# Fused transformer layers on one core: the indexer's relu and additions a head later, its weight splits two heads ahead, and another order of splitting and scaling on GpSimd

## The edit

GpSimd splits the weights of heads 0 and 1 ahead of the masks, and then, in each head, splits the weights two heads ahead before it scales a part; the scaling of a four's first part moves to the end of the four before. ScalarE splits weights two heads ahead, after `qh`, and takes the relu of the head before ahead of its planes. VectorE adds the scores of the head before, in the same slot as it did those of the head itself. The first and last turns of the loops are written out where they differ. Cut to its core:

```diff
             def _(pool):
                 pool.sem_inc(w_lo, 2)
+                def w_low(n, par):
+                    pool.wait_ge(w_hi, n + 1)
+                    nc.gpsimd.tensor_tensor(wl[:, par, :, :], raw[:, par, :, :], f32(wh[:, par, :, :]), ALU.subtract
+                                            ).then_inc(w_lo, 1)
+                def four(i, last=False):
+                    for e in range(4):
+                        if not (last and e >= 2):
+                            w_low(i * 4 + (e + 2), e % 2)
+                        if e < 2:
+                            beside.pool_scale(pool, i, e + 1)
+                        elif e == 3:
+                            beside.pool_scale(pool, i + 1, 0)
+                w_low(0, 0)
+                beside.pool_scale(pool, 0, 0)
+                w_low(1, 1)
                 nc.gpsimd.memset(c.mask[:, :, :, :], 0.0).then_inc(masked, 1)
...
-                def w_low(n, par, nth, i, e):
...
-                    if e < 3:
-                        beside.pool_scale(pool, i, e)
-                heads(pool, w_low)
-                beside.pool_scale(pool, NF_BESIDE, 0)
+                with pool.Fori(0, NF_BESIDE - 1) as i:
+                    four(i)
+                four(NF_BESIDE - 1, last=True)
...
             def _(act):
-                def head(n, par, i, e):
+                def q_high(n, par):
                     act.wait_ge(q_done, n + 3)
                     act.wait_ge(scored, n + 1)
                     nc.scalar.activation(qh[:, par, :], c.bank(par), ACT.Copy).then_inc(q_hi, 1)
...
+                def four(i, first=False, last=False):
+                    for e in range(4):
+                        n, par = i * 4 + e, e % 2
+                        q_high(n, par)
+                        if not (last and e >= 2):
+                            split_w(i * 4 + (e + 2), par, i * 2 + (e + 2) // 2)
+                        if not (first and e == 0):
+                            relu_of(n - 1, 1 - par)
+                        if e == 0:
+                            beside.load(act, i, 2)
+                        beside.scalar_planes(act, i, planes_at(2 * e))
+                        if e:
+                            beside.scalar_copy(act, i, e - 1)
+                            beside.store(act, i, e - 1)
+                        beside.scalar_planes(act, i, planes_at(2 * e + 1))
+                        if e in (1, 2):
+                            beside.load(act, i, e - 1)
...
             def _(dve):
+                def four(i, first=False):
+                    for e in range(4):
+                        n, par = i * 4 + e, e % 2
+                        q_low(n, par)
+                        if e:
+                            beside.vector_scale(dve, i, e - 1)
+                        beside.vector_planes(dve, i, planes_at(2 * e))
+                        if not (first and e == 0):
+                            adds(n - 1, 1 - par)
+                        beside.vector_planes(dve, i, planes_at(2 * e + 1))
+                        if e < 2:
+                            beside.prepare(dve, i, e + 1)
+                        elif e == 3:
+                            beside.prepare(dve, i + 1, 0)
```

More of the change, by code:

```diff
@@ L923, in _ @@
                                         base=0, pattern=[[0, B], [-1, S]], channel_multiplier=1).then_inc(masked, 1)
-                def w_low(n, par, nth, i, e):
-                    pool.wait_ge(w_hi, n + 1)
-                    nc.gpsimd.tensor_tensor(wl[:, par, :, :], raw[:, par, :, :], f32(wh[:, par, :, :]), ALU.subtract
-                                            ).then_inc(w_lo, 1)
-                    if e < 3:
-                        beside.pool_scale(pool, i, e)
-                heads(pool, w_low)
-                beside.pool_scale(pool, NF_BESIDE, 0)
+                with pool.Fori(0, NF_BESIDE - 1) as i:
+                    four(i)
+                four(NF_BESIDE - 1, last=True)
                 pool.wait_ge(summed, IDX_H * B + 2 * B)
@@ L987, in head, with relu_of @@
                     nc.scalar.activation(qh[:, par, :], c.bank(par), ACT.Copy).then_inc(q_hi, 1)
[L988 to L992, removed]
+                def relu_of(n, par):
                     act.wait_ge(scored, n + 3)
@@ L996, in head @@
                                          c.banks(2 + 2 * par, 2), ACT.Relu).then_inc(relued, 1)
[L997 to L1001, removed]
+                def four(i, first=False, last=False):
[15 more added lines that the diff above has]
+                            beside.load(act, i, e - 1)
                 beside.scalar_begin(act)
                 split_w(0, 0, 0)
[L1005 to L1012, removed]
+                split_w(1, 1, 0)
+                four(0, first=True)
+                with act.Fori(1, NF_BESIDE - 1) as i:
+                    four(i)
+                four(NF_BESIDE - 1, last=True)
+                relu_of(IDX_H - 1, 1)
             @block.vector
@@ L1020, in _, with q_low @@
                 dve.wait_ge(found_zero, 1)
-                def head(n, par, nth, i, e):
+                def q_low(n, par):
                     dve.wait_ge(q_hi, n + 1)
@@ L1024, in head, with adds @@
                     nc.vector.tensor_tensor(ql[:, par, :], c.bank(par), f32(qh[:, par, :]), ALU.subtract).then_inc(q_lo, 1)
-                    if e:
-                        beside.vector_scale(dve, i, e - 1)
-                    beside.vector_planes(dve, i, planes_at(2 * e))
+                def adds(n, par):
                     dve.wait_ge(relued, n + 3)
@@ L1033, in head @@
                                                        ALU.mult, ALU.add).then_inc(summed, 1)
[L1034 to L1038, removed]
+                def four(i, first=False):
[12 more added lines that the diff above has]
+                            beside.prepare(dve, i + 1, 0)
                 beside.vector_begin(dve)
-                heads(dve, head)
+                four(0, first=True)
+                with dve.Fori(1, NF_BESIDE) as i:
+                    four(i)
+                adds(IDX_H - 1, 1)
                 dve.wait_ge(base, 1)
```

## What the kernel has to compute

```python
iq = (hidden_states @ idx_wq_w).reshape(b, s, IDX_H, IDX_D)      # 16 heads of 128
ik = hidden_states @ idx_wk_w
iw = hidden_states @ idx_weights_w * IDX_H ** (-0.5)
idx_scores = jnp.einsum('bqn,bnqk->bqk', iw,
                 jax.nn.relu(jnp.einsum('bqnd,bkd->bnqk', iq, ik))) * IDX_D ** (-0.5)
idx_scores = jnp.where(causal, idx_scores, -jnp.inf)
_, topk_idx = jax.lax.top_k(idx_scores, TOPK)                    # 128 of 256 keys
```

```python
normalized = flat / jnp.where(absmax == 0, 1.0, absmax)
idx = jnp.searchsorted(bounds, normalized)
return (NF4_CODE[idx] * absmax).reshape(shape)
```

## Baseline

| | |
|---|---|
| median of 3 runs | 2839.29 us |
| the profiled execution | 2842.17 us, span 2840.3 us |
| mean granted TensorE clock, whole span | 0.931 of full speed |
| TensorE (PE) busy, whole span | 2422.1 us (85%) |
| VectorE (DVE) busy | 1565.5 us (55%) |
| ScalarE (ACT) busy | 1201.0 us (42%) |
| GpSimd (POOL) busy | 858.6 us (30%) |
| `ql` of the first and of the sixteenth head (line 1024) start at | 146.9 and 383.7 us |

### Profiler output for the unedited kernel

The page is one execution under the profiler, slowest core; times in us unless marked ns, Lnnn a source line. Parts: engine busy times, 40 slices in busy tenths (PEclk is TensorE's granted clock), DMA queues, the critical chain, the costliest instruction groups (busy, mean ns, idle before and its releaser), DMA issues. The chain is left out here.

```text
span 2840.3 us, 41945 instructions
## 1 busy us (share of the span) xinstructions
PE 2422.1 (85%) x13539; PEld 1993.0 (70%) x13578; DVE 1565.5 (55%) x3012; ACT 1201.0 (42%) x2494; POOL 858.6 (30%) x959
## 2 busy tenths in 40 slices
PE   4576743888889888789949999999999999998898
PEld 3444422776666766568738989898989898987687
DVE  5543466666666666553236666666666666665521
ACT  1333311656655566232125545454545454543321
POOL 0111103434444344100045353534343434321000
PEclk8688865999999999889969999999999999999899
DMA  4011101011110110040020101010101010000400
GB/s 147 30 49 37 37 19 61 5 53 44 48 46 20 48 44 20 25 123 1 1 67 9 38 9 38 9 38 9 38 9 37 9 34 12 8 9 2 122 1 30
DMA packets 63999, 98.25 MB, mean 35 GB/s; under 512 B 6778, under 2 KB 35194, under 8 KB 62330
## 3 DMA queue, kind: packets, MB, share of 16 engines
q1 hardware_dynamic: 54074, 78.50, 8.6%
q10 hardware_dynamic: 9792, 17.83, 2.0%
HBM read 84.51 MB, written 15.99 MB: 35 GB/s over the span
## 5 line engine op out<-in xcount | busy, mean ns | idle before, releaser
L1770 POOL TENSOR_SCALAR a_prob<-a_prob,a_rec 128x768 f32<-128x768 f32 x256 | 232.7, 909 | 567.7 <-DVE a_rec L2047 567.6
L1938 ACT ACTIVATE a_ph<-psum 128x768 fp32r<-128x768 f32 x256 | 207.8, 812 | 436.9 <-PE psum L1815 436.9
L2052 DVE TENSOR_TENSOR a_pl<-psum,a_ph 128x768 fp32r<-128x768 f32 x256 | 245.0, 957 | 117.6 <-ACT a_ph L1938 117.5
L2041 DVE TENSOR_REDUCE a_nmax<-psum 128x1 f32<-128x768 f32 x256 | 244.3, 954 | 60.7 <-PE psum L87 59.4
L87 PE MATMUL psum<-a_ph,a_vh 128*128 128x256 f32 x768 | 236.1, 307 | 8.5 <-DVE a_ol L2058 7.1
L1931 ACT ACTIVATE a_prob<-psum,a_nmax 128x768 f32<-128x768 f32 x256 | 229.9, 898 | 17.0 <-DVE a_nmax L2041 15.8
L1815 PE MATMUL psum<-ident,a_prob 128*128 128x128 f32 x1536 | 212.6, 274 | 5.7 <-POOL a_prob L1770 3.0
L87 PE MATMUL psum<-a_pl,a_vh 128*128 128x256 f32 x768 | 216.1, 281 | 0.0
L87 PE MATMUL psum<-a_ph,a_vl 128*128 128x256 f32 x768 | 215.9, 281 | 0.0
L1815 PEld LDWEIGHTS psum<-ident,a_prob 128*128 128x128 f32 x1536 | 179.4, 141 | 23.6 <-issue 6.4
L87 PE MATMUL psum<-a_kh,a_qh 128*128 128x384 f32 x512 | 175.3, 342 | 7.0 <-issue 4.8
(11 more groups left out here) (287 smaller groups left out, 6686.0 us busy)
## 6 DMA issues: line engine op xcount, KB each, us to landing
a_raw<-in_group SPq DMA_DIRECT2D x8, 2048.0 KB, 7.7
a_raw<-in_group SPq DMA_DIRECT2D x8, 1536.0 KB, 8.8
g_wl<-dequantised SPq DMA_DIRECT2D x22, 512.0 KB, 3.6
dq_v<-in_nf ACTq DMA_DIRECT2D x35, 256.0 KB, 2.7
dequantised<-dq_turned ACTq DMA_DIRECT2D x33, 256.0 KB, 2.1
a_raw_o<-in_wo SPq DMA_DIRECT2D x16, 512.0 KB, 3.6
ix_raw<-in_idx_wq SPq DMA_DIRECT2D x16, 256.0 KB, 2.7
g_wl<-dequantised SPq DMA_DIRECT2D x44, 48.0 KB, 2.2
```

Source lines behind the costliest of these rows:

```text
L1770: nc.gpsimd.tensor_scalar(prob[:, v % 2, :], prob[:, v % 2, :], rec[:, v % 2:v % 2 + 1], 1.0, ALU.mult, ALU.mult).then_inc(normed, 1)
L1938: nc.scalar.activation(key_tiles(ph[:, (v // 2) % 2, :, (v % 2) * P:(v % 2 + 1) * P]), turned_banks, ACT.Copy).then_inc(pt_hi, 1)
L2041: nc.vector.tensor_reduce(nmax[:, s:s + 1], c.psum[:, 2 * s:2 * s + 2, 0:HK], mybir.AxisListType.XY, ALU.max, negate=True).then_inc(maxed, 1)
L2052: nc.vector.tensor_tensor(key_tiles(pl[:, m, :, cols]), turned_banks, f32(key_tiles(ph[:, m, :, cols])), ALU.subtract).then_inc(pt_lo, 1)
```

## A guess before measuring

No engine was taken as full between about 135 and 390 us; TensorE, the longest, stopped 78.5 us in waits for order. Terms 41 + 27 + 12 - 12 = 68 us gave 2771 us, range 2748 to 2800.

## Measured

Change in run time: -3.3%.

The changed kernel took 2748.65 us (median of 4 runs, 2747.33 to 2749.5) against 2841.07 us for the kernel before (median of 4). The ratio is 0.9674, with a 95% interval of 0.9657 to 0.9690: 92.4 us less.

A forecast was written before the change was run, and what follows sets the result against it.

The forecast's parts named there:

- Waits: TensorE between about 135 and 390 us: 41 us of waits for VectorE's planes vanish, 27 us of low-weight waits come back.
- Clock: TensorE after long idle time: the clock was low; once fed, it regains about 12 of its roughly 180 busy us.
- New waits at the turn: Turn of the loop: next turn's first part prepared, scaled and compared just before TensorE needs it; 3 us in four turns, 12 us.
- VectorE doesn't bind: VectorE, at 26 of 55 us, would then be busy about 26 of 40 us and not limit the stage.
- The way to slower: Splits beside VectorE's planes stretch both, ScalarE holds back scores and planes: 0.5 us in each of 16 heads, 2847 us; slower: 0.03.

## Afterwards

### Why the prediction was right, and where its sum was off

The main cause of the measured 92.4 us: in the indexer's heads TensorE no longer waits for planes that stood behind the relu and additions of the scores it had just made. With the relu and additions moved a head later, and nothing else, the kernel took 2759.47 us, 80.4 us less than before: the 41.3 us of waits for planes went, those for low weights fell from 37.2 to 17.2 us, and TensorE's busy time fell by 24.9 us. With the relu alone put back into its own head the changed kernel took 2771.67 us, 67.0 us less than the kernel before in the same comparison (2838.70 us), so the late additions by themselves carry most of it. The earlier splits and GpSimd's new order alone gave 17.7 us, and 10.8 us on top of the late relu and additions.

The prediction was 2771 us in a range of 2748 to 2800 us; measured were 2748.65 us, 0.65 us inside its lower bound. That the time still fell within the range is luck: two terms of the sum were wrong in the same direction, by 28 us together.

- **Waits: right.** The prediction said that the 41 us of waits for planes would vanish, and all but 10 of the 37 us for low weights, 68 us. TensorE's waits in the stage fell from 79.3 to 12.1 us, by 67.2 us, and the 11.0 us left are one wait at the start of the stage.
- **Clock: right mechanism, mis-sized.** It put 12 us on the clock that a fed TensorE regains. Busy time for the same 792 matmul records fell from 181.37 to 153.18 us, by 28.2 us, about 25 of them clock by the estimate from half-microsecond windows. The rest comes with the stops too, as far as is known: twelve stops of 1.3 us, with the relu alone put back, made busy time 2.2 us longer at an equal mean clock. What was mis-sized is the price of the stops: the prediction named the low clock after the long stops at the turn of the loop only, and said nothing of the twelve short ones (3.4 to 3.5 us). It also read the clock from two windows with 0.91 and 0.88; the mean of the whole stage was 0.85. Windows of the kernel before, each the 4 us after a stop (6.74 us at the turn, then 3.46 and 3.47 us inside it), with the granted clock third from the end:

```profile
270.90:274.90 4.00, 3.96 (x9) 3.14 (x10) 1.53 (x5) 0.66 (x2) 0.00 (x0) 0.50 0.23 66
...
222.30:226.30 4.00, 3.19 (x14) 1.28 (x14) 3.75 (x11) 0.38 (x1) 1.54 (x2) 1.00 0.00 0
238.90:242.90 4.00, 4.00 (x10) 1.47 (x11) 2.88 (x9) 0.38 (x1) 1.54 (x2) 0.50 0.00 0
```

  The same short stop is followed by full clock once and half clock the other time. With only the splits moved, the 6.7 us stops gave way to three of 3.1 to 3.5 us and the twelve short ones stayed; TensorE was still busy 174.81 us, 21.6 us over the changed kernel. And three stops of 7.2 us put into the changed kernel raised its busy time by 8.8 us, so about 2.9 us of clock are lost with each; three such stops explain less than half of what was lost.
- **New waits at the turn: wrong.** It set 12 us against the gain, 3 us in each of four turns, where the next part is prepared, scaled and compared just before TensorE needs it. TensorE waited there 0.3 us in all. The cost is real where the relu and additions stay in their head: with only the splits moved TensorE stopped 3.07 to 3.54 us at three turns, 10.1 us. With them late, preparation does not wait for the newest scores, and the first planes are ready in time.
- **VectorE doesn't bind: right.** VectorE was busy 23.4 to 24.4 us in windows of 35 us in which TensorE was busy 34.7 to 35.0 us.
- **The way to slower: the stretching is there, its price is not.** The strongest rival had splits and planes stretching each other and ScalarE holding back scores and planes, 2847 us. Splits still start beside planes, but now the planes stretch and not the split: five planes took 2.88 us beside one in place of 1.76 us, while the longest split fell from 2915 to 1301 ns. VectorE had the time to spare, and TensorE waited 0.3 us for a plane of ScalarE and for none of VectorE's.

The sum with the measured terms is 67 + 28 = 95 us, of which 92 us arrive. Against the 68 us forecast, 16 us more of busy time and the 12 us that were not lost are 28 us; about 1 us less of waits and the 3 us that did not arrive leave 24 us. In the profiled executions the rest of the kernel was 3.6 us longer (1.0 us ahead of the stage, 2.6 us behind it). That difference is smaller than the spread between runs of one kernel (2838.27 to 2844.65 us before), and no run took it apart.

### What to carry to other kernels

When an engine with nothing full around it stops at regular places, look in its neighbours' programs for work that depends on its newest result and stands ahead of work that it needs next; doing that dependent work one step later costs no operation and here gave 80 of 92 us. Price a removed stop with the busy time lost behind it, and count short stops as well as long ones: here 28 us of busy time, about 25 of them clock, came with 67 us of waits. Before setting a new wait against the gain, ask whether the chain behind it still starts where it did: the 3 us at each turn belonged to a chain that the late additions had cut.

### What the runs showed of the hardware that was not expected

A short stop can cost clock too. In the kernel with only the relu and additions late, TensorE stopped 1.98, 2.50 and 2.09 us at the three turns. The 4 us after each:

```profile
186.30:190.30 4.00, 4.00 (x11) 3.21 (x12) 3.06 (x9) 3.48 (x6) 0.00 (x0) 0.60 0.35 113
228.10:232.10 4.00, 3.97 (x11) 3.17 (x12) 3.10 (x9) 3.53 (x6) 0.00 (x0) 0.57 0.36 116
269.60:273.60 4.00, 4.00 (x18) 2.69 (x19) 3.18 (x10) 4.00 (x7) 0.00 (x0) 1.00 0.32 94
```

The clock was 0.60, 0.57 and 1.00 of full speed: mostly the lower of its two levels (1.2 GHz) after two of them, the upper one (2.4 GHz) after the third. Which it is can't be told from the length of the stop: in the kernel before, seven of the twelve stops of 3.4 to 3.5 us were followed by 4 us at 0.50 to 0.64, and five by 4 us at 1.00. The Trainium skill, "TensorE: Matmul & The Clock Gate", Part 1: The HAM clock gate, says that the clock has these two states, that the slow one is the default, and that activity releases it. By that rule the trace agrees: 0.50 behind every stop of about 7 us, 1.00 in the full windows of the changed kernel.

GpSimd and VectorE slow each other in pairs of operations, though VectorE's sum hardly moved. In the changed kernel:

```profile
224.41 1.29 POOL L923 TENSOR_TENSOR ix_wl<-ix_raw,ix_wh 128x512 fp32r<-128x512 f32 x1 [1.54 <-ACT ix_wh L994]
224.45 2.88 DVE L437 TENSOR_SCALAR dq_plane_d<-dq_v 128x512 f16<-128x512 f32 x5
...
228.82 1.76 DVE L437 TENSOR_SCALAR dq_plane_d<-dq_v 128x512 f16<-128x512 f32 x5
```

and in the kernel before:

```profile
255.88 2.92 POOL L927 TENSOR_TENSOR ix_wl<-ix_raw,ix_wh 128x512 fp32r<-128x512 f32 x1 [12.25 <-ACT ix_wh L982]
255.91 1.76 DVE L437 TENSOR_SCALAR dq_plane_d<-dq_v 128x512 f16<-128x512 f32 x5
```

After, five planes took 2.88 us where a split ran beside them and 1.76 us where none did, and the split kept its length. Before, the planes kept their 1.76 us and the split took 2.92 us, where most splits took 1.27 us. VectorE's busy time in the stage was still 106.27 us against 106.84 us before. The Trainium skill, "SBUF — State Buffer", Who interferes with whom, says that these two engines share a pair of ports under an exclusive lock and that, of two operations that need it, the one that issues second waits. That one side keeps its length and the other stretches agrees with a lock. The order does not show: in both kernels the trace has the split starting first, by 0.03 to 0.04 us, and yet once the planes stretch and once the split. No run here took it apart.
